# Starting the expert tiles from a first table while the last batch is routed, in a fused attention and mixture-of-experts layer

### Which function is being tuned?

```python
x = x + attention(layernorm(x))            # 16 heads of 64, causal, K and V through a rank-128 projection
logits = layernorm(x) @ Wr                 # 8 experts
top_vals, top_idx = top_k(logits, 2)
rw = softmax(top_vals)
g, u = xn @ Wg[e], xn @ Wu[e]              # 128 -> 512, for each chosen expert e
eo = (silu(g) * u) @ Wd[e] * 12 ** -0.5    # 512 -> 128
out = x + sum over the 2 chosen experts of rw * eo
```

### Which lines change?

Two tables, and the last routing moved into the first 28 turns.

The kernel after builds a first table during the last batch's steps. It counts the rows of batches 0 to 5 (batch 6's are routed meanwhile), takes the full tiles of each expert only, and keeps the first 28 of them. These 28 turns are unrolled, and between them stands what had stood alone: the last batch's residual, normalisation, logits, choice, ranks, rows and scatters, and a second table for the other 43 slots, which go through the loop as before. The number of slots stays 71. For that, buffers move: the row ring to the queries' and keys' buffer, the transposed h to the probabilities' one, the last batch's routing to the bank of the values' product; the expert results share one bank instead of two. The normalisation of the last batch moves from VectorE to GpSimd, the idle matmuls go, and the weight splits are regrouped.

```diff
+COUNTED = B - 2
+EARLY_TURNS = 7
+EARLY = EARLY_TURNS * RING
...
-        eo_ps = [low_ps[:, 0:P], low_ps[:, T:T + P]]
+        eo_ps = low_ps[:, 0:P]
+
+        def post_bank(b):
+            return post_ps[:, :] if b < B - 1 else y_ps
...
-        SPLIT_HI = {STEPS - 22: 1, STEPS - 14: 5, STEPS - 3: 0, STEPS - 2: 4, STEPS - 1: 2}
-        SPLIT_LO = {STEPS - 20: 1, STEPS - 12: 5, STEPS - 2: 0, STEPS - 1: 4}
-        SPLIT_END = [6, 3, 7]
+        SPLIT_HI = {STEPS - 22: [1], STEPS - 14: [5], STEPS - 3: [0], STEPS - 2: [4, 2], STEPS - 1: [6, 3, 7]}
+        SPLIT_LO = {STEPS - 20: [1], STEPS - 12: [5], STEPS - 2: [0], STEPS - 1: [4]}
+        SPLIT_END = [2, 6, 3, 7]
... SyncE
+            sp.wait_ge(S["table_done"], 1)
+            sp.wait_ge(S["rows_written"], 16 * (K * NT * COUNTED + FILLS + 1))
+            sp.wait_ge(S["s_ready"], NT * STEPS)
+            for m in range(EARLY_TURNS):
+                for q in range(RING):
+                    load_tile(m, q)
+                if m == 1:
+                    store_x(B - 1)
+            sp.wait_ge(S["table_done"], 2)
+            sp.wait_ge(S["rows_late"], 16 * K * NT * (B - COUNTED))
+            with sp.Fori(EARLY_TURNS, TURNS) as m:
... GpSimd
             post_scatter(B - 2, 3, 8)
-            post_rstd(B - 1)
-            post_scatter(B - 1, 0, 8)
...
+            def late(j):
+                if j == 2:
+                    post_rstd(B - 1)
+                    post_xn2(B - 1)
+                if 12 <= j < 12 + K * NT:
+                    post_scatter(B - 1, j - 12, j - 11)
+
             pool.wait_ge(S["table_done"], 1)
-            pool.wait_ge(S["x_out"], 16 * B)
-            for q in range(RING):
-                scatter_tile(0, q)
-            with pool.Fori(1, TURNS) as m:
+            pool.wait_ge(S["x_out"], 16 * COUNTED)
+            for m in range(EARLY_TURNS):
+                for q in range(RING):
+                    scatter_tile(m, q)
+                    late(RING * m + q)
+            pool.wait_ge(S["table_done"], 2)
+            pool.wait_ge(S["x_late"], 16 * (B - COUNTED))
+            with pool.Fori(EARLY_TURNS, TURNS) as m:
... ScalarE
+            def late(j):
+                if j == 5:
+                    post_xn2T(B - 1)
+                if j == 7:
+                    post_gap(B - 1)
+
             tile_xT(0, 0)
+            post_out(B - 1)
+            for m in range(EARLY_TURNS):
+                for q in range(RING):
+                    turn(m, q, first=(m == 0 and q == 0))
+                    late(RING * m + q)
... VectorE
+                if n > STEPS - NP and k in (1, 4, 6):
+                    table_early(k)
...
+            def table_early(k):
+                if k == 1:
+                    count_rows()
+                    count_tiles(0, tiles_of[:, 0, 4:4 + E])
+                    running_sum(tiles_of[:, 0, :])
+                if k == 4:
+                    tab(nc.vector.tensor_scalar(jump[:, :], tiles_of[:, 0, 4:4 + E], float(-P), float(REGION), ALU.mult, ALU.add))
+                    pass_experts(0, EARLY)
+                    place_slots(0, EARLY)
+                if k == 6:
+                    tab(nc.vector.tensor_scalar(done[:, 0, 1:1 + E], ends[:, 0, 4:4 + E], float(EARLY), None, ALU.min))
+                    tab(nc.vector.tensor_tensor(done[:, 1, 0:E], done[:, 0, 1:1 + E], done[:, 0, 0:E], ALU.subtract))
+                    order_slots(0, EARLY)
+
+            def table_late(k):
+                if k == 0:
+                    count_rows()
+                    count_tiles(P - 1, tiles_of[:, 1, 4:4 + E])
+                if k == 1:
+                    tab(nc.vector.tensor_tensor(tiles_of[:, 2, 4:4 + E], tiles_of[:, 1, 4:4 + E], done[:, 1, 0:E], ALU.subtract))
+                    running_sum(tiles_of[:, 2, :])
+                if k == 2:
+                    ...
+                    pass_experts(EARLY, SLOTS)
+                if k == 3:
+                    place_slots(EARLY, SLOTS)
+                if k == 4:
+                    ...
+                if k == 5:
+                    order_slots(EARLY, SLOTS)
+
+            def order_slots(first, end):
+                tab(nc.vector.memset(table_f[:, 2, first:first + 1], 1.0))
+                ...
+                nc.vector.tensor_copy(table[:, :, first:end], table_f[:, :, first:end]).then_inc(S["table_done"], 1)
...
-            post_xn2(B - 1)
...
+            for e in SPLIT_END:
+                split_lo(e)
...
+            def late(j):
+                if j == 1:
+                    post_x2(B - 1)
+                if j == 2:
+                    post_stats(B - 1)
+                if j == 3:
+                    post_aggr(B - 1)
+                if j == 7:
+                    post_choose(B - 1)
+                if j == 8:
+                    post_chosen(B - 1)
+                if j == 10:
+                    post_rows(B - 1)
+                if j == 11:
+                    post_weights(B - 1)
+                if 12 <= j < 18:
+                    table_late(j - 12)
... TensorE
-            step(B - 1, NP, cur=False, nxt=False, v=False)
-            idle(mid_ps, 3)
-            post_out(B - 1)
-            idle(mid_ps, 24)
-            post_xn2T(B - 1)
-            idle(mid_ps, 4)
-            post_logits(B - 1)
-            idle(mid_ps, 9)
-            post_ranks(B - 1)
-            idle(mid_ps, 70)
+            values(STEPS - 1, NP - 1, False)
...
-                seen(pe, S["eo_done"], j - 1)
+                seen(pe, S["eo_done"], j)
...
+            def late(j):
+                if j == 0:
+                    post_out(B - 1)
+                if j == 5:
+                    post_xn2T(B - 1)
+                if j == 6:
+                    post_logits(B - 1)
+                if j == 9:
+                    post_ranks(B - 1)
+                if j == EARLY - 2:
+                    pe.wait_ge(S["table_done"], 2)
+
             pe.wait_ge(S["table_done"], 1)
+            load_expert(0, 0)
+            seen(pe, S["routing"], ROUTING * (B - 2) + 14)
+            tile_xT(0, 0)
+            project_out(STEPS - 1, NP - 1)
             pe.wait_ge(S["split_lo"], E)
             pe.wait_ge(S["ffn_down_in"], 16 * E)
-            load_expert(0, 0)
-            tile_xT(0, 0)
-            for q in range(RING):
-                turn(0, q, first=(q == 0))
-            with pe.Fori(1, TURNS) as m:
+            for m in range(EARLY_TURNS):
+                for q in range(RING):
+                    turn(m, q, first=(m == 0 and q == 0))
+                    late(RING * m + q)
+            with pe.Fori(EARLY_TURNS, TURNS) as m:
```

More of the change, by code:

```diff
@@ L35 @@
 TURNS, LEFT = divmod(SLOTS, RING)
+COUNTED = B - 2
+EARLY_TURNS = 7
+EARLY = EARLY_TURNS * RING
+assert COUNTED * T * K - E * (P - 1) > (EARLY - 1) * P
 SCALE = HD ** -0.5
@@ L124, in layer @@
         count_i = sb("count_i", [1, E], I32)
-        tiles_of = sb("tiles_of", [1, E])
-        ends = sb("ends", [1, E])
+        tiles_of = sb("tiles_of", [1, 3, 4 + E])
+        ends = sb("ends", [1, 2, 4 + E])
+        done = sb("done", [1, 2, 1 + E])
         jump = sb("jump", [1, E])
-        past, jumps = (prob[0:1, o:o + SLOTS * (E - 1)].rearrange("p (j e) -> p j e", e=E - 1) for o in (0, T))
+        past, jumps = (W_ffn[0:1, 1, o:o + SLOTS * (E - 1)].rearrange("p (j e) -> p j e", e=E - 1) for o in (0, T))
         table_f = sb("table_f", [1, 3, SLOTS])
@@ L143, in layer @@
         up_lo = XT[:, :, :].rearrange("p a n -> p (a n)").rearrange("p (e n) -> p e n", e=E)
-        x_in_tile = [routed[:, 0, q, :] for q in range(RING)]
+        qk_flat = qk_sb[:, :, :, :].rearrange("p a b n -> p (a b n)").bitcast(F32)
+        x_in_tile = [qk_flat[:, q * ROW:(q + 1) * ROW] for q in range(RING)]
         xT_tile = [xT_sb[:, q, :, :] for q in range(2)]
@@ L147, in layer @@
         h_sb = [prob[:, (2 + q) * T:(3 + q) * T] for q in range(2)]
-        hT_sb = [outT, y_sb]
+        hT_sb = [PT[:, a, 0, :, :].rearrange("p i q -> p (i q)") for a in range(2)]
         eo_sb = [prob[:, 4 * T + q * C:4 * T + (q + 1) * C] for q in range(RING)]
@@ L166, in layer @@
         u_ps = [mid_ps[:, 0:T], mid_ps[:, T:2 * T]]
-        eo_ps = [low_ps[:, 0:P], low_ps[:, T:T + P]]
+        eo_ps = low_ps[:, 0:P]
+        def post_bank(b):
+            return post_ps[:, :] if b < B - 1 else y_ps
         ROUTING = 21
         SCATTERS = {7: (0, 3), 8: (3, 6), 1: (6, 8)}
-        SPLIT_HI = {STEPS - 22: 1, STEPS - 14: 5, STEPS - 3: 0, STEPS - 2: 4, STEPS - 1: 2}
-        SPLIT_LO = {STEPS - 20: 1, STEPS - 12: 5, STEPS - 2: 0, STEPS - 1: 4}
-        SPLIT_END = [6, 3, 7]
-        SPLIT_ORDER = [SPLIT_HI[n] for n in sorted(SPLIT_HI)] + SPLIT_END
+        SPLIT_HI = {STEPS - 22: [1], STEPS - 14: [5], STEPS - 3: [0], STEPS - 2: [4, 2], STEPS - 1: [6, 3, 7]}
+        SPLIT_LO = {STEPS - 20: [1], STEPS - 12: [5], STEPS - 2: [0], STEPS - 1: [4]}
+        SPLIT_END = [2, 6, 3, 7]
+        SPLIT_ORDER = [1, 5, 0, 4, 2, 6, 3, 7]
         def scores_at(i, h):
@@ L217, in layer @@
```

(132 more changed lines are left out.)

8 lines of the change are left out of this document (removed).

### What does the profiler show before the change?

How to read it: one execution, slowest core, us unless ns; L and a number is a source line. 1 busy time by engine, 2 the same in 40 slices (tenths; PEclk the granted TensorE clock), 3 DMA queues, 4 the chain that set the end, 5 groups by cost and what they waited for, 6 DMA issues and landing times. The chain is left out here.

```text
span 929.9 us, 20719 instructions
## 1 busy us (share of the span) xinstructions
PE 901.1 (97%) x6260; PEld 654.4 (70%) x6264; DVE 635.6 (68%) x2387; ACT 619.4 (67%) x1614; POOL 584.6 (63%) x592
## 2 busy tenths in 40 slices
PE   7999999999999999999999999999888999999996
PEld 3676677667767766776777677667545888888885
DVE  5676787877777777777888787786863454445553
ACT  4777777777777778777877787787622455555542
POOL 5374675578478657946875795657553466555555
PEclk9999999999999999999999999999999999999999
DMA  6496510000000000000000000000011333333332
GB/s 183 190 363 245 182 45 1 10 27 1 2 19 18 1 7 19 12 1 18 19 1 4 22 12 2 13 23 2 1 38 38 41 48 48 46 44 44 45 46 26
DMA packets 43997, 44.38 MB, mean 48 GB/s; under 512 B 4352, under 2 KB 35968, under 8 KB 43920
## 3 DMA queue, kind: packets, MB, share of 16 engines
q0 software_dynamic: 16528, 26.03, 11.7%
q1 hardware_dynamic: 27392, 17.39, 6.8%
HBM read 15.28 MB, written 28.12 MB: 47 GB/s over the span
## 5 line engine op out<-in xcount | busy, mean ns | idle before, releaser
L350 POOL TENSOR_TENSOR prob<-prob,row_inv 128x512 f32<-128x512 f32 (+3 forms) x256 | 320.3, 1271 | 216.3 <-DVE row_inv L666 216.2
L484 ACT ACTIVATE prob<-prob,neg_max 128x256 f32<-128x256 f32 (+3 forms) x512 | 280.7, 550 | 13.2 <-issue 4.6
L1024 PE MATMUL low_ps<-PT,v_sb 128*64 128x512 f32 (+3 forms) x1024 | 152.0, 439 | 1.2 <-ACT PT L490 1.2
L1024 PEld LDWEIGHTS low_ps<-PT,v_sb 128*64 128x64 f32 x1024 | 68.2, 136 | 93.0 <-issue 64.4
L433 POOL DMA_INDIRECT out<-prob,meta_row x71 | 110.7, 1560 | 35.1 <-issue 34.5
L671 DVE COPY PT<-low_ps 128x512 f32<-128x512 f32 (+1 forms) x128 | 104.9, 819 | 35.0 <-PE low_ps L1011 32.9
L1011 PEld LDWEIGHTS low_ps<-ident,prob 128*128 128x128 f32 x640 | 75.2, 141 | 53.1 <-POOL prob L350 27.0
L900 DVE TENSOR_TENSOR prob<-mid_ps,prob 128x512 f32<-128x512 f32 x71 | 49.1, 691 | 82.1 <-ACT prob L589 66.4
L495 ACT ACTIVATE v_sb<-mid_ps 128x512 f32<-128x512 f32 x64 | 38.3, 598 | 99.4 <-PE mid_ps L954 99.2
L659 DVE CUSTOM_DVE_ANT_0 prob<-mid_ps,mask 128x128 f32<-128x128 f32 (+1 forms) x256 | 93.4, 421 | 13.7 <-PE top_ps L997 6.7
L484 ACT ACTIVATION_READ_ACCUMULATOR prob<-prob,neg_max 128x1 f32 x512 | 95.7, 187 | 0.0
(11 more groups left out here) (179 smaller groups left out, 1811.5 us busy)
## 6 DMA issues: line engine op xcount, KB each, us to landing
routed_rows<-W_dn POOLq DMA_DIRECT2D x8, 2080.0 KB
routed<-routed_rows SPq DMA_DIRECT2D x71, 65.0 KB
X<-in_L_attn_x SPq DMA_DIRECT2D x8, 256.0 KB, 5.5
W_ffn<-in_L_ffn_Wg SPq DMA_DIRECT2D x8, 256.0 KB, 4.7
W_ffn<-in_L_ffn_Wu SPq DMA_DIRECT2D x8, 256.0 KB, 5.0
W_dn<-in_L_ffn_Wd SPq DMA_DIRECT2D x8, 256.0 KB, 4.6
out<-X SPq DMA_DIRECT2D x8, 256.0 KB
out<-prob,meta_row POOLq DMA_INDIRECT x71
```

What stands on the lines that cost most here:

```text
L350: nc.gpsimd.tensor_tensor(p_pair(i), p_pair(i), row_inv[:, i, :].unsqueeze(2).to_broadcast([P, 2, P * (i + 1)]), ALU.mult).then_inc(S["nor ...
L484: nc.scalar.activation(p_at(i, h), p_at(i, h), ACT.Exp, bias=neg_max[:, i, h:h + 1], scale=-1.0, accum_out=row_sum[:, i, h:h + 1]).then_in ...
L1024: last = nc.tensor.matmul(y_ps[h * HD:(h + 1) * HD, j * P:T], v_sb[:, half, j, o + h * HD:o + (h + 1) * HD], PT[:, h, j, j:NT, :].rearrang ...
```

### How long did it take before?

| what | value |
|---|---|
| time, median of 3 runs (range) | 930.25 us (929.28 to 933.92) |
| the profiled execution | 931.64 us, span 929.9 us |
| TensorE busy | 901.1 us (97%), idle matmuls included |
| VectorE, ScalarE, GpSimd busy | 635.6, 619.4, 584.6 us |
| expert tiles | 71 |

### What was predicted before the run?

TensorE was taken to set the expert phase's pace, 2.88 us for each of 71 tiles. 28.7 - 3 - 4 - 4 - 2, about 16 us saved, takes 930.25 to 914 us, range 904 to 922.

### Faster or slower?

Change in run time: -1.6%.

| | before | after |
|---|---|---|
| median (range) | 930.3 us (929.28 to 933.92) | 915.64 us (914.5 to 917.29) |
| ratio, 95% interval | | 0.9837 (0.9806 to 0.9868) |
| profiled execution, span | 931.64, 929.9 us | 917.29, 915.3 us |
| TensorE busy | 901.1 us (97%) | 878.5 us (96%) |

The account below looks back on a forecast made before the run.

Parts of the forecast that it names:

- a stretch without tiles: TensorE between the last output projection (680.53) and the first tile's transpose (709.22): tiles begin right after the projection, saving about 28.7 us.
- 13 come back inside the expert phase: Costs of the work moved between tiles: routing groups 3, normalisation wait 4, gate exponential 4, remaining late work 2 us.
- The wait for GpSimd's normalisation: After TensorE's sixth tile: 3.2 us of normalisation stands behind three result scatters, each waiting for a landing; 4 us wait.
- The exponential for the gates: On ScalarE between two silus: two table loads of 1.28 us plus the wait for the choice; 4 us.
- TensorE's routing groups: Four groups now standing between tiles on TensorE, one of them 0.66 us before; put at 3 us together.
- the rest of the late work: GpSimd's eight row scatters, VectorE's table work and more changes of expert in the second table: 2 us.
- One bank for the expert results: Expert phase: should cost nothing, as VectorE empties the bank before the next down product.
- Each early tile at the pace of a landing: Slower case: GpSimd falls behind, 28 tiles take 4.5 instead of 2.88 us, 45 us lost, about 947; slower given 0.04.

### Why was the prediction right?

It said 914 us, and 915.64 was measured. Its account was: 28.7 us of a stretch without tiles go, 13 come back inside the expert phase, 16 remain. The main mechanism held; that the total came so near is in part luck, as terms that were missing and terms that were too large cancelled. The traces of the two kernels, by the first and the last of the 71 down products:

| where | saved or added, us | how it is read |
|---|---|---|
| end of the last projection to the first gate product | -30.3 | 680.53 to 710.72 before; 683.56 to 683.42 after |
| attention, to its last value product | +3.0 | 676.35 before, 679.37 after |
| first down product to the last | +11.7 | 716.20 to 920.89 before, 688.92 to 905.32 after |
| last down product to the end of the span | +1.0 | 9.01 before, 9.98 after |
| sum | -14.6 | spans 929.9 and 915.3 |

The lines behind it (timelines, before and then after; the last value product, the first gate product, the first and the last down product):

```profile
676.35 2.37 PE L1024 MATMUL low_ps<-PT,v_sb 128*64 128x512 f32 x16 [1.21 <-ACT PT L490]
710.72 0.59 PE L952 MATMUL top_ps<-Wb,xT_sb 128*128 x1
716.20 1.05 PE L1184 MATMUL low_ps<-W_dn,outT 128*128 x8
...
920.89 1.15 PE L1184 MATMUL low_ps<-W_dn,outT 128*128 x8 [0.77 <-ACT outT L595]
```

```profile
679.37 2.38 PE L1129 MATMUL low_ps<-PT,v_sb 128*64 128x512 f32 x16 [1.21 <-ACT PT L524]
...
688.92 1.05 PE L1280 MATMUL low_ps<-W_dn,PT 128*128 x8
...
905.32 1.15 PE L1280 MATMUL low_ps<-W_dn,PT 128*128 x8 [0.77 <-ACT PT L622]
```

**The main cause** is the first line. Before, the routing of the last batch, the scatter of its rows and the table stood between attention and the first tile, and TensorE ran idle matmuls meanwhile. Now tiles run from the last projection on, and that routing runs between the first 28 of them. The first tile's transpose even stands ahead of the projection, so that 30.3 us go, 1.6 us more than the 28.7 that were forecast. The gain needs enough tiles to cover the routing: with only 24 tiles in the first table the kernel took 925.28 us, with TensorE standing 7.88 us for the rows of the second table's first tile. With 28 tiles those rows are there about 3.6 us before they are wanted (an estimate: the last row scatter, issued at 764.49 us, plus the 5.8 us from it to the transpose of the second table's first tile where TensorE had to wait, against that transpose at 773.86).

**The wait for GpSimd's normalisation** was forecast as 4 us, for the reason that it stands behind three result scatters whose landings are waited for one by one. The reason held; the term was too small. TensorE stood 5.7 us, and that tile was 8.4 us longer in all, with its added transposes and a granted clock of 0.71 around the wait. The forecast had counted the four multiplications (3.2 us) and not the two operations ahead of them that make the inverse deviation, which take GpSimd 0.75 and 1.04 us, and it had no price for the clock. With the normalisation one result scatter earlier the wait fell to 1.92 us and the kernel took 912.24 us.

**The exponential for the gates** was put at 4 us and cost less. The tile beside it and the one after were 0.37 and 1.54 us longer than usual, about 1.9 us together. The ScalarE timeline shows why:

```profile
715.19 0.60 ACT L616 ACTIVATE prob<-top_ps 128x512 f32<-128x512 f32 x1
715.80 1.28 ACT L577 ACT_TABLE_LOAD   x1
717.93 0.21 ACT L577 ACTIVATE gap_exp<-gap 128x4 f32<-128x4 f32 x1 [0.84 <-DVE gap L888]
718.20 0.59 ACT L622 ACTIVATE PT<-out_ps 128x512 f32<-128x512 f32 x1
718.81 1.28 ACT L616 ACT_TABLE_LOAD   x1
720.10 0.60 ACT L616 ACTIVATE prob<-top_ps 128x512 f32<-128x512 f32 x1
```

The first table load (715.80) ran while ScalarE would have waited for the choice anyway, up to 717.93; the forecast had added the two.

**TensorE's routing groups and the rest of the late work** were put at 3 and 2 us. The group with the normalised rows' transposes takes 1.12 us and is part of the 8.4 above; the tiles with the logits and with the ranks were 0.96 and 0.19 us longer than usual. So the sixth to the tenth tile hold 11.5 of the 11.7 us of the third line, and for the rest of the late work about 0.2 is left (an estimate, as tiles differ by 0.1 us in both kernels). Against the 13 forecast, 4.4 us too little for the wait met 2.1 too much for the exponential and 3.6 too much here. One bank for the expert results cost nothing, as forecast: ahead of the down products TensorE's idle time is 1.0 us behind ScalarE's copies and 1.6 us of its own issue, and none is put down to VectorE's emptying of the bank.

**What the account left out** is attention: VectorE builds the first table inside three steps of the last batch, and these grew by 1.67, 1.20 and 1.29 us, which with 1.1 us less in other steps delays the last value product by 3.0 us. The prediction had put VectorE's table work into one term of 2 us and priced no step of attention. With the first table alone added to the kernel before, two of the steps grew by the same amounts, and the whole took 935.91 us instead of 929.97. The 1.0 us at the end was not forecast either: it lies behind the issue of the last result scatter (923.30 before, 907.74 after), and its cause stays open. So the total was near because these 4 us were met by errors on the other side: 1.6 us more from the start, and 1.3 us less lost between the tiles.

**What TensorE waits for in the early turns**, apart from the exponential, is GpSimd. GpSimd's stream is in order, and holds result scatters, the normalisation and the row scatters. When the late routing steps behind the normalisation, the row scatters included, were put two turns later, TensorE's wait at the sixth tile went, but the last row scatter was issued at 764.28 us, where it had been (764.49), as two more result scatters now stood ahead of the row scatters. TensorE stood for its rows 20 tiles later, and the kernel took 915.61 us in the median, no gain. Moving GpSimd's normalisation forward did help. Each early tile at the pace of a landing, the way in which the kernel was to end slower, did not come true: from the eleventh to the 27th tile the down products are 2.88 us apart but for one (3.25).

### What carries over to other kernels?

A serial stretch between two phases can be filled with work of the next phase that needs only part of the inputs; count how long the hidden chain is on the engine that ends it last, and give it at least as many tiles, landing and load included. Where that engine works in order, putting the late steps further back can bring the wait back at a later place, if the engine's last piece of work does not come earlier by it: first try to move the engine's own work forward, into a time in which it waits for a landing. Work that is "off the path" on VectorE still has to be priced in the steps where it is put.

### What did the runs show of the hardware?

A VectorE operation on 1 x 8 elements took 1.39 us where the same one took 0.21 us in the kernel before (line 857 there, beside a GpSimd operation of 0.19 us) and 0.16 us for the second table (from 734.0 us). The timeline of the kernel after, around one part of the first table:

```profile
606.91 2.04 POOL L374 TENSOR_TENSOR prob<-prob,row_inv 128x256 f32<-128x256 f32 x2 [0.24 <-DVE row_inv L703]
607.57 1.39 DVE L781 TENSOR_SCALAR count_i<-count 1x8 int32<-1x8 f32 x1
```

It ends at 608.96, as GpSimd's multiplications end (608.95). Two more of the first table's operations end beside GpSimd's: one on 1 x 196 elements of 1.51 us at 640.23 (GpSimd's at 640.02), one on 1 x 8 of 1.39 us at 662.88 (662.86). For the second table the like operations take 0.46 us, on 1 x 301 elements, and 0.15 us. So the three waits come to about 3.5 us, an estimate from these durations, against the 4.2 us by which the three steps grew: most of the first table's price is not its arithmetic. The Trainium skill, SBUF — State Buffer, section "SBUF: two separate sides", says that a GpSimd operation and a VectorE operation that is in a two-port mode or has two inputs in SBUF use one port pair in common, which whichever starts first holds as an exclusive lock for its whole instruction, with the other blocked; the trace agrees in these three places, though it does not show the mode of the first operation, which has one input.

The scatter that adds 128 rows to the output takes long to land, and not always as long: from the start of the first one's issue to the gate that waited for its landing it was 4.92 us (691.30 to 696.22), for the second 3.42 us (696.95 to 700.37), and in the chain of waits one is followed for 3.50 us.
